# Four-head graph attention: the weighted rows and the node matrix in float32 and one product, in place of three bfloat16 parts

## The edit

Before, pf = G x p (float32) was split into three bfloat16 parts pfs by two casts and two subtractions, S was bfloat16, and the product had 3F = 60 columns. Now pf has two buffers and is itself the operand, S is float32, the product has F = 20 columns, and acc and au have a third of their width. VectorE's remaining 17 operations of a group stand in another order: the accumulation (au, acc) lies between the steps of the maximum, whose last steps (dm, m) now end the group.

```diff
-            au = sb("au", [P, 3, H, FH])
-            pf = sb("pf", [P, K, F])
-            pr = sb("pr", [P, K, F])
-            pfs = sb("pfs", [P, 2, K, 3, F], BF16)
+            au = sb("au", [P, H, FH])
+            pf = sb("pf", [P, 2, K, F])
...
-            S = wide[1][:, 2 * K * P:4 * K * P].bitcast(BF16).rearrange("p (r k c) -> p r k c", r=4, k=K)
+            S = wide[1][:, 2 * K * P:6 * K * P].bitcast(F32).rearrange("p (r k c) -> p r k c", r=4, k=K)
...
-                        ins = nc.tensor.matmul(u[:, 0:3 * F], S[:, j % 4, k, :], pfs[:, j % 2, k, :, :].rearrange("p q f -> p (q f)"),
+                        ins = nc.tensor.matmul(u[:, 0:F], S[:, j % 4, k, :], pf[:, j % 2, k, :],
...
-                    v.tensor_tensor(pf[:, :, :].rearrange("p k (h f) -> p k h f", h=H), G[:, jw, :, 0:F].rearrange("p k (h f) -> p k h f", h=H),
-                                    p[:, s, :, :].unsqueeze(3).to_broadcast([P, K, H, FH]), ALU.mult).then_inc(s_split, 1)
+                    v.tensor_tensor(pf[:, s, :, :].rearrange("p k (h f) -> p k h f", h=H), G[:, jw, :, 0:F].rearrange("p k (h f) -> p k h f", h=H),
+                                    p[:, s, :, :].unsqueeze(3).to_broadcast([P, K, H, FH]), ALU.mult).then_inc(s_rhs, 1)
...
-                    v.tensor_copy(q[0], pff).then_inc(s_split, 1)
...
-                    v.tensor_tensor(pr[:, :, :], pff, q[0], ALU.subtract).then_inc(s_split, 1)
...
-                    v.tensor_copy(q[1], pr[:, :, :]).then_inc(s_split, 1)
...
-                    v.tensor_tensor(q[2], pr[:, :, :], q[1], ALU.subtract).then_inc(s_rhs, 1)
...
+                if ut is not None:
+                    old = acc[:, bass.ds(block_of(ju), 1), :].rearrange("p a (h f) -> p (a h) f", h=H)
...
+                    v.tensor_tensor(au[:, :, :], old, alpha[:, ju, :].unsqueeze(2).to_broadcast([P, H, FH]), ALU.mult)\
+                        .then_inc(s_au, 1)
+                if at is not None:
+
+                    dve.wait_ge(s_step, 6 * at + 5)
+                    v.tensor_tensor(mn[:, :], tabs[:, s, 0, 1, :], tabs[:, s, 1, 1, :], ALU.add).then_inc(s_step, 1)
+                if ut is not None:
+                    dve.wait_ge(s_U, ut + 1)
+                    dve.wait_ge(s_au, ut + 1)
+                    v.tensor_tensor(old.rearrange("p h f -> p (h f)"), au[:, :, :].rearrange("p h f -> p (h f)"),
+                                    pU[0][:, 0:F], ALU.add).then_inc(s_acc, 1)
...
-            v.tensor_copy(acc[:, :, 0:F], rows[:, :, 0:F]).then_inc(s_rows, 1)
-            v.memset(acc[:, :, F:3 * F], 0.0)
+            v.tensor_copy(acc[:, :, :], rows[:, :, 0:F]).then_inc(s_rows, 1)
...
-            for q in range(1, 3):
-                c(v.tensor_tensor(acc[:, :, 0:F], acc[:, :, 0:F], acc[:, :, q * F:(q + 1) * F], ALU.add))
```

More of the change, by code:

```diff
@@ L750, in attention @@
         else:
-            s_ST, s_L, s_z, s_d, s_p, s_split, s_S, s_rhs, s_au, s_near, s_Lc = (
-                sem(x) for x in ("s_ST", "s_L", "s_z", "s_d", "s_p", "s_split", "s_S", "s_rhs", "s_au", "s_near",
+            s_ST, s_L, s_z, s_d, s_p, s_S, s_rhs, s_au, s_near, s_Lc = (
+                sem(x) for x in ("s_ST", "s_L", "s_z", "s_d", "s_p", "s_S", "s_rhs", "s_au", "s_near",
                                  "s_Lcopied"))
@@ L1078, in several_heads @@
                 s, so, jw, jz, ju = j % 2, (j + 1) % 2, (j - 2) % RING, (j - 1) % RING, (j - 4) % RING
-                pff = pf[:, :, :]
-                q = [pfs[:, s, :, i, :] for i in range(3)]
                 if at is not None:
@@ L1096, in several_heads @@
                     v.tensor_tensor(t1[:, :], mt, ab, ALU.add).then_inc(s_step, 1)
-                if wt is not None:
-                    dve.wait_ge(s_split, 4 * wt + 1)
-                    v.tensor_copy(q[0], pff).then_inc(s_split, 1)
[L1100 to L1104, removed]
-                    v.tensor_tensor(pr[:, :, :], pff, q[0], ALU.subtract).then_inc(s_split, 1)
[L1106 to L1114, removed]
-                    v.tensor_copy(q[1], pr[:, :, :]).then_inc(s_split, 1)
[L1116 to L1120, removed]
-                    v.tensor_tensor(q[2], pr[:, :, :], q[1], ALU.subtract).then_inc(s_rhs, 1)
                 if zt is not None:
@@ L1130, in several_heads @@
                 if at is not None:
-                    dve.wait_ge(s_step, 6 * at + 4)
-                    v.tensor_tensor(tabs[:, s, 1, 1, :], t3[:, :], tabs[:, s, 0, 1, :], ALU.subtract).then_inc(s_step, 1)
+                    dve.wait_ge(s_step, 6 * at + 1)
+                    v.scalar_tensor_tensor(t2[:, :], t1[:, :], SLOPE, t1[:, :], ALU.mult, ALU.max).then_inc(s_step, 1)
                 if zt is not None:
@@ L1139, in several_heads @@
                 if at is not None:
-                    dve.wait_ge(s_step, 6 * at + 5)
-                    v.tensor_tensor(mn[:, :], tabs[:, s, 0, 1, :], tabs[:, s, 1, 1, :], ALU.add).then_inc(s_step, 1)
+                    if g_ge(at, 2):
+                        dve.wait_ge(s_L, at - 1)
+                    v.tensor_scalar(tabs[:, s, :, 0, :], ad3[:, bass.ds(blk, 1), :, :].rearrange("p a q h -> p (a q) h"),
+                                    0.0, None, ALU.add)
+                    dve.wait_ge(s_step, 6 * at + 2)
+                    v.tensor_tensor(t3[:, :], t2[:, :], mb, ALU.max).then_inc(s_step, 1)
                 if zt is not None:
@@ L1147, in several_heads @@
                 if at is not None:
+                    dve.wait_ge(s_step, 6 * at + 3)
+                    v.tensor_copy(tabs[:, s, 0, 1, :], t3[:, :]).then_inc(s_step, 1)
+                if zt is not None:
+                    dve.wait_ge(s_z, 2 * zt + 2)
+                    v.tensor_tensor(d[:, so, :, :], zl[:, so, :, :], L[:, :, 1, :], ALU.subtract).then_inc(s_d, 1)
+                if at is not None:
+                    dve.wait_ge(s_step, 6 * at + 4)
+                    v.tensor_tensor(tabs[:, s, 1, 1, :], t3[:, :], tabs[:, s, 0, 1, :], ALU.subtract).then_inc(s_step, 1)
+                if ut is not None:
+                    old = acc[:, bass.ds(block_of(ju), 1), :].rearrange("p a (h f) -> p (a h) f", h=H)
+                    dve.wait_ge(s_alpha, ut + 1)
+                    if g_ge(ut, 1):
+                        dve.wait_ge(s_acc, ut)
+                    v.tensor_tensor(au[:, :, :], old, alpha[:, ju, :].unsqueeze(2).to_broadcast([P, H, FH]), ALU.mult)\
+                        .then_inc(s_au, 1)
+                if at is not None:
+                    dve.wait_ge(s_step, 6 * at + 5)
[5 more added lines that the diff above has]
+                                    pU[0][:, 0:F], ALU.add).then_inc(s_acc, 1)
+                if at is not None:
                     dve.wait_ge(s_step, 6 * at + 6)
@@ L1151, in several_heads @@
                     v.tensor_tensor(dm[:, j, :], mb, mn[:, :], ALU.subtract).then_inc(s_tab, 1)
[L1152 to L1155, removed]
                     dve.wait_ge(s_tab, at + 1)
                     v.tensor_scalar(mb, mn[:, :], 0.0, None, ALU.add)
[L1158 to L1169, removed]
             def leaky(g, j, turn):
@@ L2143, in _ @@
             dve.wait_ge(s_w, 64)
-            F = HEADS * FH1
-            for q in range(1, 3):
-                c(v.tensor_tensor(acc[:, :, 0:F], acc[:, :, 0:F], acc[:, :, q * F:(q + 1) * F], ALU.add))
-            acc4 = acc[:, :, 0:F].rearrange("p b (h f) -> p b h f", h=HEADS)
+            acc4 = acc[:, :, :].rearrange("p b (h f) -> p b h f", h=HEADS)
             def ch(x):
@@ L2266, in program @@
             k.norm_T(XT, scatter=[(2, 884, 940)])
-            with nc.sbuf_tensor("acc2", [P, NB, 3 * HEADS * FH1], F32) as acc, \
+            with nc.sbuf_tensor("acc2", [P, NB, HEADS * FH1], F32) as acc, \
                     nc.sbuf_tensor("m2", [P, NB, HEADS], F32) as m, nc.sbuf_tensor("adst2", [P, NB, HEADS], F32) as adst, \
```

## What the kernel has to compute

```python
h = (x_flat @ W_gat).reshape(M, HEADS, NUM_EXPERTS)      # 4 heads of 4 features
a_src = (h * att_src).sum(-1)
a_dst = (h * att_dst).sum(-1)
e = jax.nn.leaky_relu(a_src[src] + a_dst[dst], negative_slope=0.2)
e_max = jax.ops.segment_max(e, dst, num_segments=M)
ee = jnp.exp(e - e_max[dst])
denom = jax.ops.segment_sum(ee, dst, num_segments=M)
alpha = ee / (denom[dst] + 1e-16)
msg = h[src] * alpha[:, :, None]
agg = jax.ops.segment_sum(msg, dst, num_segments=M).reshape(M, HEADS * NUM_EXPERTS) + b_gat
scores = _layernorm(agg, ln_gamma, ln_beta).reshape(M, HEADS, NUM_EXPERTS).mean(1)
# then: the two best of four experts for each node, softmax of their scores,
# x @ W1 + b1, gelu, @ W2 + b2 of each expert, weighted sum
```

## The kernel as it stood

| | before |
|---|---|
| median of 3 runs | 8366.09 us (8336.29 to 8430.12) |
| span of the profiled execution | 10135.9 us |
| PE (TensorE) busy in it | 5607.1 us, 55% |
| DVE (VectorE) busy | 5408.9 us, 53% |
| ACT (ScalarE) busy | 3574.8 us, 35% |
| POOL (GpSimd) busy | 5820.9 us, 57% |
| first and last start of the four-head accumulation (L1168) | 8033.4 and 9915.1 us |

### Profiler output for the unedited kernel

How to read it: one execution, slowest core, us unless ns; L and a number is a source line. 1 busy time by engine, 2 the same in 40 slices (tenths; PEclk the granted TensorE clock), 3 DMA queues, 4 the chain that set the end, 5 groups by cost and what they waited for, 6 DMA issues and landing times. The chain is left out here.

```text
span 10135.9 us, 117817 instructions
## 1 busy us (share of the span) xinstructions
PE 5607.1 (55%) x22610; PEld 3254.8 (32%) x22610; DVE 5408.9 (53%) x18918; ACT 3574.8 (35%) x11436; POOL 5820.9 (57%) x6709
## 2 busy tenths in 40 slices
PE   0000001295242339946777775777761488988887
PEld 0000001194121115533444443444441144444445
DVE  7445570194200002236666665666662487787777
ACT  0000000042000002214666643666650266666662
POOL 2677727705777770055666656666657566565650
PEclk9999995597566669977887886887885567676668
DMA  4111100010000000003333322333320111111113
GB/s 132 23 26 23 23 7 5 7 45 13 2 23 1 1 1 0 0 23 90 92 91 91 92 67 75 92 91 91 92 73 1 28 23 23 22 23 22 22 22 103
DMA packets 476251, 426.31 MB, mean 42 GB/s; under 512 B 269726, under 2 KB 409876, under 8 KB 475668
## 3 DMA queue, kind: packets, MB, share of 16 engines
q0 software_dynamic: 214016, 282.62, 12.1%
q1 hardware_dynamic: 224020, 120.13, 4.4%
q10 hardware_dynamic: 37632, 17.48, 0.7%
HBM read 341.50 MB, written 78.72 MB: 41 GB/s over the span
## 5 line engine op out<-in xcount | busy, mean ns | idle before, releaser
L452 POOL DMA_INDIRECT pay_sorted<-pay,pos x1856 | 1835.4, 989 | 1761.5 <-PEq L1223 556.4
L796 POOL DMA_INDIRECT G<-tab_gat,pay x1856 | 1766.2, 952 | 1063.7 <-issue 461.9
L796 POOL DMA_INDIRECT G<-tab_rt,pay x1216 | 1150.9, 946 | 800.1 <-PE pLU L873 366.1
L870 PE MATMUL pU<-G,PM 128*128 128x257 f32 x3712 | 1272.9, 476 | 360.0 <-ACT PM L967 188.5
L276 POOL DMA_INDIRECT attr_sorted<-rows,pos x832 | 857.4, 1031 | 440.5 <-issue 255.4
L870 PEld LDWEIGHTS pU<-G,PM 128*128 128x128 f32 x3712 | 810.6, 242 | 521.4 <-ACT PM L967 228.5
L1084 DVE TENSOR_REDUCE mt<-pW 128x4 f32<-128x2048 f32 x304 | 695.7, 2288 | 187.6 <-PE pW L834 98.2
L1685 DVE TENSOR_TENSOR t<-pO,BL 128x1024 f32<-128x1024 f32 (+1 forms) x78 | 90.7, 1163 | 1242.3 <-remote 767.0
L816 PE MATMUL pA<-identb,G 128*20 128x128 bf16 (+1 forms) x3072 | 443.8, 253 | 433.1 <-issue 206.0
L915 ACT ACTIVATE aT<-pA 20x256 bf16<-20x256 bf16 (+1 forms) x1232 | 513.0, 416 | 452.6 <-PE pA L816 192.2
L1669 ACT ACTIVATE H<-pH,B 128x512 f32<-128x512 f32 (+1 forms) x312 | 206.8, 664 | 1261.4 <-remote 775.6
(11 more groups left out here) (326 smaller groups left out, 12325.1 us busy)
## 6 DMA issues: line engine op xcount, KB each, us to landing
pay_sorted<-pay,pos POOLq DMA_INDIRECT x1856, 2.1
G<-tab_gat,pay POOLq DMA_INDIRECT x1856
G<-tab_rt,pay POOLq DMA_INDIRECT x1216
expert_parts<-pos SPq DMA_DIRECT2D x144, 128.0 KB
yl<-expert_parts SPq DMA_DIRECT2D x36, 512.0 KB, 3.8
attr_sorted<-zattr SPq DMA_DIRECT2D x1, 16896.0 KB
rows<-attr_sorted ACTq DMA_DIRECT2D x256, 66.0 KB
attr_sorted<-rows,pos POOLq DMA_INDIRECT x832
```

The source lines that it names most:

```text
L452: pool.indirect_dma_start(out=out, out_offset=bass.IndirectOffsetOnAxis(ap=self.pos[g][:, lo + n:lo + n + 1], axis=0), in_=self.pay[g][:, ...
L796: pool.indirect_dma_start(out=G[:, j, k, 0:R], out_offset=None, in_=table, in_offset=bass.IndirectOffsetOnAxis(ap=pay[:, g % (2 * PART), k ...
L870: ins = nc.tensor.matmul(u[:, 0:F], PM[:, j % 2, k * P:(k + 1) * P], G[:, j, k, 0:F], start=(k == 0), stop=(k == K - 1))
```

## On the chip

Faster: a run takes 1.6% less time than it did.

The kernel after takes 8228.76 us (8215.26 to 8265.89, four runs); the kernel before, in the same rounds, 8369.14 us. The ratio is 0.9836, with a 95% interval of 0.9803 to 0.987: 140 us less. The time lies in the range of the prediction, 39 us above its point.

What follows compares the result with a forecast made beforehand. It took VectorE, TensorE and GpSimd as near-equal floors, groups staying near 5.0 us at the high clock and TensorE deciding the rest. A mean of 5.65 us, 0.6 less, times 304 took 180 us off 8366: 8190 us, between 7990 and 8420.

Steps and rivals of the forecast that it cites:

- The size of VectorE's saving: VectorE, four-head stage: four small operations fewer, 0.13 us each, 0.5 us a group, plus 0.1 us for accumulation and interleaving; 5.0 to 4.4.
- The price of the product: TensorE: four float32 products, eight passes, cost 1.1 us a group, between 0.56 us (short bfloat16 price) and 1.97 us (dense price).
- What is won is mostly the clock: Four-head stage: groups stay near 5.0 us at the high clock; less idle time gets TensorE the high clock more often.
- GpSimd as a floor of 5.0 us: GpSimd: four gathers of 0.95 us, each with 0.3 us of issue before it, come to 5.0 us a group.
- The row that the prediction named: Profile rows of GpSimd's gathers, rows 1, cited for 0.95 us a gather and 5.0 us a group.
- The sum: Four-head stage: mean group from 6.25 to 5.65 us, 0.6 us less, over 304 groups 180 us off 8366.
- the stretch at 0.50: Profile stretch before the change, clock 0.50: TensorE busy all of 25.00 us, four reductions begin, 6.25 us a group.
- that at 0.93: Profile stretch before the change, clock 0.93: TensorE busy 19.04 us for five reductions, 3.8 us a group.
- TensorE's 7.9 us at the low clock: TensorE, four-head stage after the change: needs about 7.9 us a group at a clock of 0.50.
- The way to the other side: Clock stays low, TensorE sets 7.9 us for six groups in ten, mean 6.7, 8500 us; over 1% slower had chance 0.25.

Runs made afterwards that it cites:

- the second trace: The kernel after, unchanged, run and profiled once more: 8245.99 us against 8388.75 for the kernel before beside it, ratio 0.9836.

## Review

### Why the prediction was right, and which step of it was not

**The main cause.** The kernel is 140 us faster because VectorE finishes a group of edges sooner: a group in which it waits for next to nothing went from 5.08 to 4.52 us. With the float32 product and the narrower accumulation alone, and the four split operations kept in the old order, the kernel took 8458.7 us against 8365.5 for the kernel before: it was slower. With VectorE's group shortened and reordered as well it took 8228.8 us (8246.0 in a second set of runs); with that same short group but one bfloat16 part in place of the float32 operand, two of the three parts left out, it took 8261.9 us. So the time follows VectorE's group and not the product. Of the two parts of VectorE's saving, the four operations brought 137 us (8321.5 us without them, in the old order), and the order brought some 75 to 95 us; the last figure compares runs of different sets, and moving the accumulation back to the end of the group, in one set, cost 120 us. The product, with the narrower accumulation that comes with it, cost 93 us while VectorE's group was long, and beside the shorter group nothing that shows. Why its price differs between the two was not settled.

In TensorE's time most of the gain is idle time: the wait ahead of its lookup of the edges' maxima, which needs VectorE's last operations, went from 105.7 us over 266 groups to 4.9 over 264. Neither half of the change closed it alone: 70.0 us were left with the product alone, and 69.2 with the short VectorE group and one bfloat16 part. Between other pairs of kernels most of the difference lies in TensorE's own work at another clock: when the accumulation went back to the end, TensorE was busy 0.35 us longer a group at 0.83 in place of 0.88, of the 0.43 us by which a group grew. How much of VectorE's saving goes into idle time and how much into the clock is measured pair by pair here, not explained.

**The size of VectorE's saving: right in its total, by luck in its parts.** The prediction took 0.5 us for four operations and 0.1 us for the narrower, better interleaved accumulation, from 5.0 to 4.4 us a group. Measured: 5.08 to 4.52 us, 0.56 less. The parts are not the forecast ones: the four operations brought 0.28 us (4.99 to 4.71), 0.07 us each in place of 0.13; the narrower accumulation 0.09 us (5.08 to 4.99, with the splits kept) and the order 0.19 us (4.71 to 4.52), 0.28 us in place of 0.1. The two misses cancel. The Trainium skill, "VectorE: DVE Perf Modes", section "Rules for kernel authors", says of chained operations to keep their count low, not their semaphores. The four operations, 0.28 us a group, bear that out; but order is worth as much here as two or three operations. At the end of a group dependent neighbours started 0.20 to 0.29 us apart, and two pairs of independent ones 0.10 us, and the measurement decides.

**The price of the product: right, as a choice between two bounds.** The estimate was 1.1 us a group, taken between 0.56 and 1.97 us with no reason given for the point. At the high clock the eight passes took 1.04 us, and the mean over both clocks was 1.18 us (311.1 us over 264 groups), where the bfloat16 product took 0.32 us. Its weight loads run nearly as long as it does: in the same timeline eight float32 weight loads take 0.97 us, and four bfloat16 ones 0.17 us, 0.12 against 0.04 us each. That the loads set its price is likely, but no run parts them from the passes. The Trainium skill, "TensorE: Matmul & The Clock Gate", section "Weight-path perf modes", says that the fast weight load is not on for float32; this trace agrees with a slower load.

**"What is won is mostly the clock": wrong.** The prediction expected that the groups at the high clock stay near 5.0 us, held there by GpSimd's gathers, and that the gain comes from the clock. The clock did rise, from 0.71 to 0.86. But with the product alone it rose to 0.82 too, and that kernel is 1.2% slower than before. And with one bfloat16 part in place of the float32 product, and VectorE as in the kernel after, the clock was 0.74 and the time 8261.9 us, within half a per cent of after. The clock paid the product back, and little more: TensorE was busy 5.27 us a group before and 5.19 us after, with 0.86 us more for the sums (1.18 less 0.32) and dense passes at 758 in place of 905 ns. Its idle time fell from 0.58 to 0.25 us a group.

The steps from one reduction to the next, sorted by the clock granted in them (stage without its first and last 100 us, 263 to 266 steps), show both sides:

| kernel | steps at 0.95 or more: number, mean us | steps under 0.6: number, mean us |
|---|---|---|
| before | 93, 5.16 | 95, 6.89 |
| float32 product, VectorE's splits and order kept | 159, 5.07 | 42, 7.76 |
| VectorE's short group, one bfloat16 part | 120, 4.64 | 86, 6.73 |
| after | 190, 4.61 | 21, 7.63 |

The product moved steps to the high clock and made those at the low clock 0.9 us longer; VectorE's short group took 0.5 us off each step at the high clock. Had the 190 steps of after taken 5.0 us, as predicted, with as many steps at each clock, the mean would have been 0.28 us higher (190 x 0.39 / 263, an estimate), and most of the gain gone.

**GpSimd as a floor of 5.0 us: wrong for single groups.** Its gathers still start 1.24 us apart, 5.0 us a group. (The row that the prediction named gives less, 602.0 us of work and 149.1 of issue over 159 groups, 4.7 us; the timeline gives the 5.0.) Yet at the high clock groups followed one another every 4.52 us. There are eight buffers of G, so GpSimd can fall behind and catch up in the slow groups; no run changed their number. For the mean, 5.40 us and 5.29 us in two traces, it is now close: only 145.2 us of its idle time in 1437 us is a wait for TensorE to free G (306.1 of 1556 us before).

**The sum: near by luck in part.** The forecast was 0.6 us a group, from 6.25 to 5.65; it was 0.39 us, from 5.79 to 5.40 (to 5.29 in the second trace). The 6.25 came from a trace in which the whole kernel was stretched, and the 5.65 was not added up from the terms ahead of it. Two readings were off as well: in the stretch at 0.50 three reductions begin, 6.78 us apart, and not four; in that at 0.93 the five starts lie 5.1 to 6.0 us apart. TensorE's 7.9 us at the low clock still came out near, 7.63 us over 21 steps and 7.94 over 11 in the second trace, as the base was taken too low and the product's price there too high (twice its 1.1 us for the eight passes; 1.87 us measured in a stretch at 0.50). These longer groups, in which TensorE sets the pace, take back a part of VectorE's 0.56 us: the upper decile of the distances between reductions went from 6.78 to 7.56 us.

**The way to the other side** (the clock stays low, 8500 us) is what the product alone came near to, at 8458.7 us, but with a high clock: it missed VectorE's saving, not the clock.

### What to carry to other kernels

Where two engines take turns in setting the pace, look at the idle time ahead of the one instruction that joins them (here TensorE's lookup) before the busy shares: it fell by 0.38 us a group where the stage gained 0.39. It tells where to look and not what a change is worth: when the accumulation was moved to the end of the group, it made 0.16 of the 0.43 us that a group grew by. On VectorE, count small operations by the distance of their starts, not by their durations, and place an operation of another chain between two that depend on each other. Here, work added to TensorE in its idle time was repaid in part by a higher granted clock (0.71 to 0.82 with the product alone), and work taken off it brought nothing (0.86 to 0.74 with one bfloat16 part); try the two together with the other engine's change, as neither had a price of its own.

### What the runs showed of the hardware that I had not expected

- Taking 245 us of product off TensorE in this stage (one bfloat16 part in place of float32) lowered its granted clock from 0.86 to 0.74 and brought no time (8261.9 against 8228.8 us).
- A float32 product of 20 columns with 128 x 128 weights costs 1.04 us for four products at the high clock, over half of what four dense products of 256 columns cost (1.97 us).
- At the end of a group, operations of VectorE on 4 to 20 elements that need the one ahead of them start 0.20 to 0.29 us apart; two pairs of independent ones start 0.10 us apart, and a third, the step that scales the accumulator placed behind the last step of the maximum, 0.27 us, though each is listed at 0.15 to 0.18 us. Moving the accumulation's two operations to the end of a group cost 120 us over 304 groups.
